# Layer 1: full-precision products as three one-pass products of split operands, merged score units, and a list that counts changes of tiling

## What was changed

- q and k, "pa", "pb" and "f1" take both operands as two float32r parts, high and low (rounded value, and what is left of it), and sum high x high, high x low and low x high in PSUM, where before one float32 product stood.
- The parts have to be made: of `xT` by ScalarE (high) and VectorE (low) as the bank is emptied, of the weights once, of the MLP's first weights (`g1`) once per batch row by ScalarE and GpSimd. `xT` now is one buffer for all batch rows, in two parts, so the transpose of the next row waits for the products of the last. The MLP's weights are loaded again for each batch row.
- Some score units are merged so that 9 units give the maxima and 10 the exponentials, where there were 12 and 12. The matmuls, the masks and VectorE's reductions in them stay as many; there is one exponential for each merged unit.
- The scheduler has a new table of lengths, and counts a change of the array's tiling (whole, rows, columns, parts) and the start after a wait.

```diff
--- before
+++ after
+MAX_UNITS = [[(3, 0)], [(2, 0), (0, 0)], [(1, 0), (5, 1)], [(4, 0)], [(5, 0)], [(6, 0)], [(7, 0)], [(7, 1)], [(6, 1), (4, 1)]]
+EXP_UNITS = [[(0, 0)], [(1, 0), (3, 0)], [(2, 0)], [(0, 1)], [(1, 1)], [(2, 1)], [(3, 1)], [(4, 1)], [(5, 1), (7, 1)], [(6, 1)]]
+OUT_UNITS = [((0, 1, 3, 2), 0), ((0, 1), 1), ((2, 3), 1), ((4, 5, 7, 6), 1)]
...
-SCORES = {P: 0.26, 2 * P: 0.32, 3 * P: 0.37, HALF: 0.43}
-LENGTH = {"xt": 0.55, "qk": 1.8, "pa": 1.6, "pb": 1.35, "lt": 0.5, "jw": 0.6, "fw": 0.5, "fr": 0.5, "ms": 0.5,
-          "zt": 0.55, "wo": 1.8, "e1": 0.47, "e2": 0.47, "f1": 1.85, "o": 3.55}
+LENGTH = {"xt": 0.44, "qk": 1.30, "pa": 1.18, "pb": 1.30, "lt": 0.44, "jw": 0.89, "fw": 0.44, "fr": 0.44, "ms": 0.44,
+          "zt": 0.44, "wo": 1.72, "e1": 0.23, "e2": 0.23, "f1": 1.30, "o": 3.44}
 EMPTY_A = {"xt": 0.61, "qk": 0.69, "pa": 0.55, "pb": 0.24, "lt": 0.6, "jw": 0.49, "zt": 0.6, "f1": 0.8, "mt": 0.27}
-EMPTY_V = {"qk": 0.75, "pa": 0.6, "pb": 0.43, "fw": 1.42, "fr": 0.75, "ms": 0.22, "e1": 0.75, "e2": 0.75, "o": 0.42,
+EMPTY_V = {"xt": 0.62, "qk": 0.75, "pa": 0.6, "pb": 0.43, "fw": 1.42, "fr": 0.75, "ms": 0.22, "e1": 0.75, "e2": 0.75, "o": 0.42,
            "wo": 0.68, "mt": 0.28, "ot": 1.1}
-LEAD = 20
-LAG = 5
-SPANS = {"early": (-40, -30), "late": (-24, 8), "second": (-12, 24), "mlp": (20, 74), "close": (4, 30)}
+LEAD = 18
+LAG = 3
+SPANS = {"early": (-40, -27), "late": (-25, 5), "second": (-4, 31), "mlp": (21, 75), "close": (4, 30)}
...
+def scores_length(unit, width_of):
+
+    return 0.02 + sum(max(0.107, width_of(*one) / 2400) for one in unit)
...
+            gone = [("p", "f1", b - 1, 2 * c + 1, MF // 2 - 1), ("p", "qk", 2 * b - 1, 1, c), ("p", "pb", b - 1, TC if c == 0 else NT - 1)]
+            dense(("xt", b, c, k), ("v", "normal", b, 2 * c + 1), *(gone if b else ()))
...
+MODES = {"sm": "rows", "st": "rows", "pv": "columns", "e1": "parts", "e2": "parts"}
+FIRST = {"whole": 0.107, "rows": 0.107, "columns": 0.03, "parts": 0.107}
+TURN, DRIFT = 0.1, 0.08
+SHORT, RUN = 0.2, 2
...
+                key = start
+                if e == "p":
+                    own = mode_of(name[1:])
+                    if own != mode:
+                        start = max(start, free[e] + TURN) + FIRST[own]
+                    elif name[1] == "L1" and start > free[e]:
+                        start += FIRST[own]
+                    if name[1] == "L1":
+                        key = start + DRIFT * (tasks[name][1] - LAYER1_FROM)
+                        if own == "rows" and mode != own:
+                            free_pairs = sum(from_when(one) <= start for one in choices["wide"])
+                            key += SHORT * max(0, RUN - min(free_pairs, waiting))
+                choice = (key, tasks[name][1], name, start)
+                if first is None or choice[:2] < first[:2]:
...
+        g1_raw, _ = place(body_at + 4 * KD * FF, ("g1_raw", [P, KD, FF]))
+        g1_hi, g1_lo, g2, h_at = place(body_at, ("g1_hi", [P, KD, FF], F32R), ("g1_lo", [P, KD, FF], F32R), ("g2", [P, MF, D]))
+        h1, h1_end = place(h_at, ("h1", [P, 2, MF, QUARTER]))
...
+                elif kind in ("up1", "down1"):
+                    if n == 0:
+                        drained(sp, L0_PLAN, ("o", NH - 1, TC - 1), "v")
+                    full(sp, plan, ("ms", n, NC - 1, 1))
+                    if kind == "up1":
+                        sp.dma_start(g1_raw[:, :, :], w_in[:, MLP1_AT:MLP1_AT + KD * FF]
+                                     .rearrange("p (k n) -> p k n", k=KD)).then_inc(mlp1_up_in, 16)
+                    else:
+                        sp.dma_start(g2[:, :, :], w_in[:, MLP1_AT + KD * FF:W_COLS].rearrange("p (m n) -> p m n", m=MF))\
+                          .then_inc(mlp1_down_in, 16)
...
+                    for (it, ch), off, n in places(MAX_UNITS[e[2]], max_width)[0]:
+                        for i in range(2):
+                            head = slice(i * 64, i * 64 + 64)
+                            last = mm(both[:, i * HALF + off:i * HALF + off + n], qs[head, slot, it * P:(it + 1) * P],
+                                      ks[head, slot, ch * HALF:ch * HALF + n], start=True, stop=True,
+                                      skip_group_check=True)
...
+                three = [(k, by, of) for k in range(KD) for by, of in ((0, 0), (0, 1), (1, 0))]
...
+                    b, g, w = group // 2, group % 2, weight_parts("qk")
+                    drained(pe, plan, ("xt", b, c, KD - 1), "v")
+                    for n, (k, by, of) in enumerate(three):
+                        last = mm(bank, w[by][:, k, i * D + g * P:i * D + (g + 1) * P], xT[of][:, k, tokens(TC * c, HALF)],
+                                  start=(n == 0), stop=(n == len(three) - 1))
...
+                    pe.wait_ge(g1_below, 4 * b + i + 1)
                     for j in range(2):
                         m = 2 * i + j
-                        for k in range(KD):
-                            last = mm(bank[:, j * QUARTER:(j + 1) * QUARTER], g1[:, k, m * P:(m + 1) * P],
-                                      xT[b % 2][:, k, tokens(TQ * q, QUARTER)], start=(k == 0), stop=(k == KD - 1),
+                        for n, (k, by, of) in enumerate(three):
+                            last = mm(bank[:, j * QUARTER:(j + 1) * QUARTER], (g1_hi, g1_lo)[by][:, k, m * P:(m + 1) * P],
+                                      xT[of][:, k, tokens(TQ * q, QUARTER)], start=(n == 0), stop=(n == len(three) - 1),
...
+                    f(xT_hi[:, k, tokens(TC * c, HALF)], full(act, plan, task), ACT.Copy).then_inc(drained_a, 1)
+                elif kind == "weights_hi":
+                    act.wait_ge(weights1_in, 16)
+                    own = part_of_weights(n)
+                    f(w_hi[:, own], w_raw[:, own], ACT.Copy).then_inc(weights_hi, 1)
+                elif kind == "above":
+                    r = task[2]
+                    at = slice(r * D, (r + 1) * D)
+                    drained(act, plan, ("e1", n, r), "v")
+                    f(g1_hi[:, :, at], g1_raw[:, :, at], ACT.Copy).then_inc(g1_above, 1)
...
+                elif kind == "weights_lo":
+                    own = part_of_weights(b)
+                    dve.wait_ge(weights_hi, b + 1)
+                    V.tensor_tensor(w_lo[:, own], w_raw[:, own], w_hi[:, own].bitcast(F32), ALU.subtract)\
+                        .then_inc(weights_lo, 1)
+                elif kind == "xt":
+                    c, k = task[2:]
+                    bank, at = full(dve, plan, task), tokens(TC * c, HALF)
+                    drained(dve, plan, task, "a")
+                    V.tensor_tensor(xT_lo[:, k, at], bank, xT_hi[:, k, at].bitcast(F32), ALU.subtract).then_inc(drained_v, 1)
...
+                    own = g1_raw[:, :, at]
+                    V.scalar_tensor_tensor(own, full(dve, plan, task).rearrange("p (k n) -> p k n", k=KD), scale, own,
+                                           ALU.mult, ALU.add).then_inc(drained_v, 1)
...
+                elif kind == "below":
+                    r = task[2]
+                    at = slice(r * D, (r + 1) * D)
+                    pool.wait_ge(g1_above, 4 * n + r + 1)
+                    G.tensor_tensor(g1_lo[:, :, at], g1_raw[:, :, at], g1_hi[:, :, at].bitcast(F32), ALU.subtract)\
+                        .then_inc(g1_below, 1)
```

More of the change, by code:

```diff
@@ L393 @@
+FIRST_SMAX2 = min(n for n, unit in enumerate(MAX_UNITS) if any(it >= TC for it, _ in unit))
+LAST_EXP = [max(n for n, unit in enumerate(EXP_UNITS) if any((t, ch) in unit for t in tiles)) for tiles, ch in OUT_UNITS]
+TICKS = 12
+ROW = NG * TICKS
 PAIRS = B * NG
 RING_COLS = 4 * S + HALF
[L395 to L403, removed]
@@ L406, with places @@
-OUT_UNITS = [(jt, ch) for jt, ch in exp_chunks() if out_tiles(jt, ch)]
-OUTS = [(g, jt, ch) for g in range(PAIRS) for jt, ch in OUT_UNITS]
-OUT_OF = {(g, t, ch): n for n, (g, jt, ch) in enumerate(OUTS) for t in out_tiles(jt, ch)}
-def exps_plan():
[L413 to L421, removed]
+def places(unit, width_of):
+    out, at = [], 0
+    for one in unit:
+        out.append((one, at, width_of(*one)))
+        at += width_of(*one)
+    return out, at
@@ new lines, in exps_plan @@
+def exps_plan():
+    plan, at, out = {}, 0, []
+    for g in range(PAIRS):
+        for n, unit in enumerate(EXP_UNITS):
+            width = 2 * places(unit, exp_width)[1]
+            if at + width > RING_COLS:
+                at = 0
+            need = max([last for low, high, last in out[-24:] if low < at + width and at < high], default=0)
+            last = max(len(OUT_UNITS) * g + k + 1 for k, (tiles, ch) in enumerate(OUT_UNITS)
+                       if any((t, ch) in unit for t in tiles))
+            plan[g, n] = (at, width, need)
+            out.append((at, at + width, last))
+            at += width
@@ L422, in exps_plan, with exps_of @@
     return plan
 EXPS_AT = exps_plan()
-EXP_AT = {e: n for n, e in enumerate(EXPS)}
+def exps_of(g, jt, ch):
+    for n, unit in enumerate(EXP_UNITS):
```

(75 more changed lines are left out.)

211 lines of the change are left out of this document (106 added, 105 removed).

## The program it belongs to

```python
xn = _layernorm(x, axis=-1)
# attention, 16 heads of 16: q, k, v
qkv = (x @ qkv_w + qkv_b).reshape(Bx, Tx, 3, H, DH)
scores = jnp.einsum('bihd,bjhd->bhij', q, k) * scale
scores = jnp.where(causal[None, None], scores, -jnp.inf)
attn = jax.nn.softmax(scores, axis=-1)
seq_out = jnp.einsum('bhij,bjhd->bihd', attn, v)
# lines (the "features"), memory value and gate
w1 = (x_prev @ w1_write)
w2 = (x @ w2_write)
r1 = (x @ w1_read)
r2 = (x @ w2_read)
mem_val = x @ memv_w + memv_b
gate = jax.nn.sigmoid(x @ memg_w + memg_b)
...
# MLP: its weights get an outer product of 16 tokens of the batch row added
h = jnp.einsum('bsd,hd->bsh', x, W1) + scale * jnp.einsum('bsd,bhd->bsh', x, m1) + b1
h = jax.nn.gelu(h, approximate=False)
out = jnp.einsum('bsh,oh->bso', h, W2) + scale * jnp.einsum('bsh,boh->bso', h, m2) + b2
```

## Where the time went without the edit

| | |
|---|---|
| time, median of 3 runs | 4015.3 us (4014.3 to 4017.3) |
| span of the profiled execution | 4018.3 us |
| mean granted TensorE clock | 0.972 |
| PE busy, whole span | 3760.5 us (94%) |
| DVE busy | 3169.5 us (79%) |
| ACT busy | 2658.1 us (66%) |
| POOL busy | 2253.1 us (56%) |

### Its profile

The page is one execution under the profiler, slowest core; times in us unless marked ns, Lnnn a source line. Parts: engine busy times, 40 slices in busy tenths (PEclk is TensorE's granted clock), DMA queues, the critical chain, the costliest instruction groups (busy, mean ns, idle before and its releaser), DMA issues.

```text
span 4018.3 us, 61587 instructions
## 1 busy us (share of the span) xinstructions
PE 3760.5 (94%) x19488; PEld 2328.4 (58%) x19488; DVE 3169.5 (79%) x6074; ACT 2658.1 (66%) x4142; POOL 2253.1 (56%) x1756
## 2 busy tenths in 40 slices
PE   7999998999999999998889999999999999999997
PEld 3656655656555565665555555565555656556564
DVE  3788999989999999999676775867758677695863
ACT  6778778777887878786345565565555655556555
POOL 4787998988999989998541321413214132141411
PEclk9999999999999999999799999999999999999999
DMA  4445554444555545555321222212222122131111
GB/s 154 125 149 168 157 164 150 156 159 154 169 159 169 157 150 162 167 167 170 124 88 36 73 73 65 75 47 72 65 65 78 52 73 65 57 96 58 57 46 28
DMA packets 251029, 442.07 MB, mean 110 GB/s; under 512 B 25860, under 2 KB 80596, under 8 KB 249812
## 3 DMA queue, kind: packets, MB, share of 16 engines
q1 hardware_dynamic: 250708, 438.14, 35.4%
HBM read 366.39 MB, written 69.21 MB: 108 GB/s over the span
## 4 chain that ended last, share of the span: by engine, by line
PE 52%; DVE 11%; ACT 7%; issue 6%; POOL 1%; DMA 1%; SPq 0%; DVEq 0%; ACTq 0%; POOLq 0%
PE ps L1521 6%; PE ps L1420 6%; PE ps L1529 6%; PE ps L1382 4%; PE ps L1401 4%; PE ps L1451 3%; PE ps L1457 3%; PE ps L1283 3%; PE ps L1333 2%; DVE ps L1921 2%; PE ps L1293 2%; DVE ps L1943 2%; PE ps L1462 1%; PE ps L1428 1%; PE ps L1277 1%
## 5 line engine op out<-in xcount | busy, mean ns | idle before, releaser
L2167 POOL TENSOR_TENSOR drive<-du,b_wide 128x1024 f32<-128x1024 f32 x512 | 1202.1, 2363 | 202.0 <-DVE held L1921 119.5
L2202 POOL TENSOR_SCALAR_AFFINE_SELECT exps<-exps 128x256 f32<-128x256 f32 x512 | 223.2, 439 | 1132.7 <-ACT exps L1546 1129.0
L1546 ACT ACTIVATE exps<-ps 128x1024 f32<-128x1024 f32 (+3 forms) x768 | 619.2, 810 | 341.8 <-PE ps L1401 318.9
L1546 ACT ACTIVATE ps<-delta,neg_a 128x512 f32<-128x512 f32 x1024 | 681.8, 685 | 151.1 <-DVE heavy L1899 137.0
L1943 DVE CUSTOM_DVE_ANT_0 ps<-ps,later 128x128 f32<-128x128 f32 (+3 forms) x1024 | 484.5, 512 | 219.5 <-PE ps L1382 209.8
L1333 PE MATMUL ps<-p_all,heavy 128*128 128x128 f32 x3072 | 443.0, 281 | 71.6 <-DVE heavy L1899 64.6
L1333 PEld LDWEIGHTS ps<-p_all,heavy 128*128 128x128 f32 x3072 | 364.4, 144 | 242.8 <-DVE heavy L1899 119.9
L1899 DVE TENSOR_TENSOR heavy<-c_wide,ps 128x512 f32<-128x512 f32 x704 | 468.1, 671 | 8.2 <-issue 4.1
L1921 DVE TENSOR_TENSOR_SCAN ps<-ps,carry,drive 128x512 f32<-128x512 f32 x352 | 441.6, 1273 | 32.5 <-ACT ps L1546 32.3
L1921 DVE TENSOR_TENSOR_SCAN ps<-ps,drive 128x512 f32<-128x512 f32 x352 | 420.3, 1214 | 49.9 <-ACT ps L1546 47.7
L1946 DVE TENSOR_REDUCE smax<-ps 128x2 f32<-128x1024 f32 x256 | 311.9, 1218 | 107.3 <-PE ps L1382 95.3
(11 more groups left out here) (197 smaller groups left out, 6568.7 us busy)
## 6 DMA issues: line engine op xcount, KB each, us to landing
b_wide<-bc_dram SPq DMA_DIRECT2D x512, 256.0 KB, 3.4
c_wide<-bc_dram SPq DMA_DIRECT2D x512, 256.0 KB, 3.5
stacks<-parts SPq DMA_DIRECT2D x192, 256.0 KB, 2.4
qs<-stacks SPq DMA_DIRECT2D x128, 192.0 KB
ks<-stacks SPq DMA_DIRECT2D x128, 192.0 KB, 4.3
x_row<-in_x SPq DMA_DIRECT2D x14, 1024.0 KB, 7.6
resid<-mix SPq DMA_DIRECT2D x9, 1024.0 KB, 5.4
x_row<-resid SPq DMA_DIRECT2D x9, 1024.0 KB, 5.4
```

The source lines that it names most:

```text
L1546: return nc.scalar.activation(out_, in_, func, **kw)
L2167: G.tensor_tensor(drive[:, g % DRIVE_SLOTS, :, :], du[:, e, :, :], wide(b_wide[:, g % B_SLOTS, :], MD), ALU.mult).then_inc(driven, 1)
```

## Expected

The prediction took TensorE to bound layer 1. From 4015 us it took 126 for products, 32 for merging and 25 for the list, and added 25 of waits: 3857 us, stated as 3855 us, range 3790 to 3940 us.

## Timing with the edit

The edit saved 2.8% of the run time.

The kernel after takes 3899.3 us (median of 4 runs, 3896.2 to 3907.6) against 4014.8 us of the kernel before in the same session: a ratio of 0.9719, with a 95% interval of 0.9706 to 0.9733. That is 115.5 us, or 2.8%, less. The prediction said 3855 us.

The account below looks back on a forecast made before the run.

Parts of the forecast that it names:

- TensorE bounds layer 1: Layer 1: TensorE, busy 481.68 of 500 us, sets the time until VectorE or a chain of waits takes over.
- The products' term: Split products on TensorE: first MLP stage 66 us, q,k units 31, values, lines and gate 29; 126 us saved.
- three one-pass products take about three quarters of what stood there: Split products: a float32 product read as four passes of about 0.24 us, so three passes save a quarter.
- Its 0.24 us for each of four passes: q,k unit: two float32 products of 512 columns in 1.91 us, read as passes of about 0.24 us.
- the memory values' products stay unchanged: Memory values: no saving counted, as 64-column products should be bound by something other than columns.
- The score units' terms: Score units: 320 fewer by merging, about 0.1 us each, save 32 us; the list saves some 25 us more.
- The waits given back: Some 25 us lost to the single `xT`, the MLP weights' split, layer 1's later start and VectorE nearer its limit.
- The way to the other side: One-pass products held by weight load or a minimum: no TensorE gain, some 30 us cost, 4045 us; 7% for slower.

Follow-up runs that it names:

- the products alone: Kernel after with score units apart and the list, lengths, spans and lead of before, three one-pass products kept: 4007.3 us, 0.9984 of the kernel before.

## Review

### Why the prediction was right in direction and range, and where its sum was off

**The main cause of the measured gain.** The kernel fell from 4014.8 to 3899.3 us because TensorE, which sets the pace of layer 1, is held 149 us less by its units there (its own time fell from 1970 to 1821 us), and only 35 us of that turned into waits. Of the 149 us, 81 are in the products made of three one-pass products and 47 in the score units. At the end of the kernel, the one-pass products are worth 63 us: with four-pass products put back and all else kept, it took 3963.1 us. The other 50 us, against 4012.6 us of the kernel before, are those of merged score units and new list, less the price of the splits: merged units with four-pass products and a blind list, one that does not count changes of tiling, took 3973.7 us.

**Which parts need each other.** The new list pays with merged units and not without. With merged units (9 and 10 for each pair of heads) a blind list cost 43 us (3942.9 us); with score units apart (12 and 12, as before) the new list, with its spans and lead, was 51 us slower than the old one (4058.5 against 4007.3 us), and slower than the kernel before. The one-pass products are worth 63 us with the new list and 31 us with the blind one, where the 63 may hold something of an order made for short products. Whether they need the merged units is not shown. With the old list and score units apart they brought 5 us (4007.3 against 4012.6 us, ratio 0.9984, interval to 1.0001), but these 5 us are what is left after the price of the splits, the single buffer and the new loads, and the 31 and 63 us are counted without that price. A plain sum without any such need gives the same times: if the splits cost 25 us, the products save 31 and the merged units, with their spans, save 64, the three runs with the old or the blind list come to 4007, 3974 and 3943 us, as measured. Three sizes fitted to three runs prove nothing, but neither do these runs speak against it. Four passes with all splits, score units apart and the old list would decide, and were not run.

**That TensorE bounds layer 1** was right for this step and is true within limits. Four passes to three took 68 us of TensorE's own time in a fixed order and moved the end by 63 us. But three passes to one (the two products with low parts left out, 3809.8 us) took 171 us of own time and moved the end by only 90 us, with 70 us more idle.

**The products' term, 126 us, was mis-sized.** On TensorE they saved 81 us. The step that failed is that three one-pass products take about three quarters of what stood there, applied to a whole unit. A unit of the first MLP stage went from 1.92 to 1.63 us, not to 1.44. But a unit of the second MLP stage, with 32 float32 passes, took 3.65 us before and that of the first, with 16, 1.92 us, so a pass of 256 columns takes (3.65 - 1.92) / 16 = 0.108 us, and 0.19 us of the unit are its start and end, which don't shrink. And a pass of the split product comes every 0.12 us, so 12 of them are 1.44 us instead of 1.30; the run with 4 passes in place of the 12 gives the same two numbers (0.68 us a unit, so 0.12 us a pass and 0.20 us for start and end). The Trainium skill, "FP8 and Floating Point Precision", section "TensorE Precision Notes", says that a true float32 product is four passes over high and low parts; the trace agrees, as a float32 product of 256 columns takes (3.65 - 1.92) / 4 = 0.43 us and a one-pass product of 256 columns 0.12 us. Each one-pass matmul has a weight load of its own where the float32 product had two for four passes; that this makes the 0.012 us a pass is argued from the records and was not tried. The q,k unit shows the same: 1.91 to 1.60 us. Its 0.24 us for each of four passes was 1.91 / 8, with the start and end of the unit in it; without them a float32 pass of 512 columns is 0.215 us, and the passes of the split product come every 0.24 us.

**That the memory values' products stay unchanged** was right: 91.9 us of own time before, 90.8 after. Its reason, that 64-column products are bound by something other than columns, fits too: after the change passes of 64 columns come every 0.11 us, those of 256 columns every 0.12 us.

**The score units' terms, 32 us for merging and 25 us for the list,** came to 47 us on TensorE (496 to 450 us, 31 of it in the maxima), not far from their 57. The merged units with a blind list and four-pass products took 27 us off the score units, and the list 19 us more. The 0.1 us for each unit saved was about right: a merged unit of four matmuls, 384 and 128 columns, has a median of 0.34 us, as one of 512 columns has by itself, where before a unit of 384 and one of 128 columns took 0.28 and 0.17 us. The sum of both terms came out near, at 50 us with four-pass products (the price of the splits in it). But they aren't terms that can be taken one at a time: the list alone moved the end by 43 us on top of the one-pass products, by 11 us (not clear of noise) on top of the four-pass ones, and, with its spans and lead, the wrong way with score units apart.

**The waits given back, 25 us,** were 35 us of idle time, and of another kind than named. The single buffer of the transposed input, the split of the MLP's weights, the start of layer 1 and a VectorE nearer its limit were blamed. In the trace, the MLP's first stage had 1.0 us of idle before it and the transposes 1.3 us, the first q,k unit started at 1976.5 us, against 1982.1 us before, and VectorE was busy for 1155 of 1500 us in mid-layer (1071 before). Idle time grew before the units of the exponentials (19 to 30 us), the value products (12 to 22 us, behind the mask and the exponentials), the features' transposes (0.5 to 12 us) and the short reductions (1 to 9 us, behind GpSimd). Before the units of the maxima it stayed at 26 us, but with more of it behind ScalarE's exponentials (6.8 to 12.1 us) and less behind VectorE. What the prediction did not name is the loads: the MLP's weights, now loaded for each batch row, run just ahead of the next row's input, whose load took 11.2 us instead of 6.1. That cost VectorE 0.8 us in the order of the kernel after, but 10.6 us with the products alone and 24.7 us with score units apart.

**The way to the other side,** three passes held by weight loads so that they cost as much as one float32 product, did not happen: a unit of the first MLP stage lost 0.29 us. Its mechanism may be there in a small measure, as the 0.012 us a pass above.

The Trainium skill, "TensorEngine Tiling (Array Packing)", section "PSUM Bottleneck", warns that making TensorE faster by tiling does nothing for the emptying of PSUM, which may become the limit. The traces agree, for a TensorE that one-pass products made faster and not tiling: its waits for VectorE's maxima and ScalarE's exponentials are among its longest in every kernel whose waits were read here, and with the products alone the longest two rose from 10.8 and 9.4 to 18.4 and 17.6 us (with VectorE's stops for late loads in the former).

**What stays open.** How the 159 us that score units apart cost in the finished kernel (4058.5 against 3899.9 us) divide: the new list, its spans and its lead were made for the merged units, and with score units apart they are 51 us slower than the old ones. 25 us of TensorE's idle time there lie at VectorE's stops for the late load of the next row's input. The spans and lead of before were not tried with merged units, the price of the splits was not measured by itself, and no run moved the new loads.

### What to carry to other kernels

Before counting on a faster product, look for what TensorE hands over next to it, and for what the faster product needs made: on an engine 96% busy, 77 us less in the products moved the end by 5 us, as 42 us became waits and 19 us went into other units. When three one-pass products replace a four-pass one, take the quarter off the passes only, not off the unit's 0.19 us of start and end, and measure the spacing of short passes (0.12 us for 256 columns here, against 0.108 us within a float32 product). Where the order of work is fixed ahead, units and list have to be changed together: with the units put back under the new list the kernel was slower than before the change. When an engine is named as the one waited for, look at what it did: here the longest waits for VectorE were waits for a load that VectorE stood behind. And to learn what a part is worth, take it away with its price and without it; the two answers are not to be compared.

### What the runs showed of the hardware that was not expected

- The granted clock fell when TensorE's passes were taken away. From 2250 to 3750 us it was 0.98 before and after, 0.96 with the products alone and with merging, products and the blind list, 0.95 with score units apart and 0.92 with one pass. The mean is one of stretches at 2.4 and 1.2 GHz: from 1950 us on the lower level was granted for 133 us before, 126 us after, 208 us with the products alone, 256 us with score units apart and 354 us with one pass. One such stretch, 13.7 us long, began at 2366.8 us of the run with score units apart, while TensorE stood idle for 5.4 us. So a wait can be paid twice, as units that lost no work get longer: in the one-pass run the value products took 331 us against 300 for the same matmuls, at 0.095 us a matmul where the level was high and 0.161 us where it was low. The score units took 504 us against 450, but only a part of that is the clock: where the level was high, a matmul of theirs still took 0.155 us against 0.145. The sum of idle time alone does not order the runs: the products alone had nearly the idle time of the kernel after (139 against 132 us) at a lower clock, but single waits of up to 4.9 us where the longest of after is 3.0 us. Which of the two counts was not separated.
- A load can stop an engine that is not short of time, and a second engine behind it. The 1 MB load of the next row's input landed 6.1 us after its issue before and 11.2 us after it in the kernel after, where two loads of 1 MB each are issued just ahead of it. With score units apart VectorE stood still for it up to 5.8 us at a time, and TensorE up to 5.7 us.
- Busy times by group can mislead on short matmuls. The groups of the MLP's first stage add up to 262.5 us before and 451.8 us after, since records of neighbouring passes now lie in different groups and overlap, while from start to start the stage fell from 253 to 209 us.
